# A convolution and mixture-of-experts block: tokens transposed in another order, and the last pair loaded and stored in pieces

### What does this kernel compute?

```python
x = x + conv_block(_ln_c(x))            # sign-activated 3x3 and 1x1 convolutions, BN, RPReLU
t = _to_tokens(x)                       # (32, 3136, 64)
# ffn: layer norm, gate, argmax over E=8 experts
idx = argmax(softmax(h @ gate_w + gate_b)); prb = its probability
hmid = relu(buf @ w1[e] + b1[e])        # D=64 -> F=256
y    = hmid @ w2[e] + b2[e]             # F=256 -> 64
t = t + nan_to_num(y[token] * (prb * kept))
x = _from_tokens(t, x)                  # back to (32, 64, 56, 56)
```

### What does the change do?

- Partition p of the token tile now takes token pairs p, p + 112, p + 224, ... instead of 28 consecutive ones. A transposed group of four then stands for 448 adjoining columns of the image, so that the add reads the bank and reads and writes RX without a stride.
- The block of the last pair (15) goes to a third part of RX and is loaded right after that of pair 14, ahead of the store of pair 13.
- The tokens of pair 15 are loaded by seven DMAs, one for each group, each with a semaphore of its own.
- Pairs 14 and 15 are stored by ScalarE's queue, one DMA of 224 KB for each group as soon as it is added.

```diff
--- before.py
+++ after.py
@@ -104,7 +104,7 @@
     PJ = 28
     PP = HW // PJ
     NG3 = PJ // GROUP
-    done_v = done_pairs.rearrange("(n p j) c -> n p j c", p=PP, j=PJ)
+    done_v = done_pairs.rearrange("(n j p) c -> n p j c", p=PP, j=PJ)
 
     ctx = ExitStack()
     with ctx:
@@ -311,6 +311,7 @@
         s_c3 = sem("images_copied")
         s_past = sem("waits_passed")
         s_out = [sem("out_even_stored"), sem("out_odd_stored")]
+        s_last = [sem(f"last_tokens_loaded_{g}") for g in range(NG3)]
 
         block = ctx.enter_context(nc.Block())
 
@@ -383,6 +384,10 @@
         def hidden(q):
 
             return (bank[2][:, 0:SUPER], bank[3][:, 0:SUPER], bank[2][:, SUPER:2 * SUPER], bank[4][:, 0:SUPER])[q]
+
+        def image_at(q):
+
+            return 2 * HW if q == PAIRS - 1 else q % 2 * HW
 
         def image_bank(odd, g):
 
@@ -548,7 +553,8 @@
                 if isinstance(q, int) and q == 0:
                     for j in range(NCH):
                         sp.wait_ge(s_x2s[j], 16 * PAIRS)
-                sp.dma_start(RX[:, odd * HW:odd * HW + HW], x2d[ds(q, 1)].rearrange("a p m -> (a p) m")).then_inc(s_rx[odd], 16)
+                at = image_at(q) if isinstance(q, int) else odd * HW
+                sp.dma_start(RX[:, at:at + HW], x2d[ds(q, 1)].rearrange("a p m -> (a p) m")).then_inc(s_rx[odd], 16)
             load(Pair(1, 1))
             for k in (2, 3):
 
@@ -654,15 +660,16 @@
             super_tiles(sp, LOAD_AT + ROUNDS * SIDE, NSUP, super_tile)
             load3(q, 0)
             reload(q, 0)
+            load_block(q + 1, 1)
             store3(q - 1, 1)
             for u in range(RING):
                 sp.wait_ge(s_back[u], 16 * SUB * len(range(u, NSUP, RING)))
-            load3(q + 1, 1)
-            reload(q + 1, 1)
-            store3(q, 0)
-            store3(q + 1, 1)
+            last_tokens = done_v[ds(q + 1, 1)].rearrange("a p j c -> (a p) j c")
+            for g in range(NG3):
+                j = slice(g * GROUP, (g + 1) * GROUP)
+                sp.dma_start(T3(1).rearrange("p (j c) -> p j c", c=P)[:, j, :], last_tokens[:, j, :]).then_inc(s_last[g], 16)
             for k in range(2):
-                sp.wait_ge(s_out[k], 16 * PAIRS // 2)
+                sp.wait_ge(s_out[k], 16 * (PAIRS // 2 - 1 + NG3))
 
 
         @block.tensor
@@ -847,7 +854,9 @@
             super_pass(0, 0, 0, l2=False, back=False)
             super_pass(1, 1, 0, back=False)
             def image_group(q, odd, g):
-                if g == 0:
+                if isinstance(q, int) and q == PAIRS - 1:
+                    pe.wait_ge(s_last[g], 16)
+                elif g == 0:
                     wait(pe, s_in3[odd], (q - odd) * 8 + 16)
                 wait(pe, s_c3, q * NG3 + g - 1)
                 for j in range(GROUP):
@@ -998,6 +1007,11 @@
             super_pass(NSUP, NSUP % RING, t=False, h=False)
             super_pass(NSUP + 1, (NSUP + 1) % RING, t=False, h=False, y=False)
             super_pass(NSUP + 2, (NSUP + 2) % RING, t=False, h=False, y=False)
+            for q in range(2 * ROUNDS, PAIRS):
+                for g in range(NG3):
+                    m = slice(g * GROUP * PP, (g + 1) * GROUP * PP)
+                    act.wait_ge(s_c3, q * NG3 + g + 1)
+                    act.dma_start(out_v[q, :, m], RX[:, image_at(q) + m.start:image_at(q) + m.stop]).then_inc(s_out[q % 2], 16)
 
 
         @block.vector
@@ -1323,8 +1337,9 @@
                 if g == 0:
                     wait_apart(dve, s_rx[odd], (q - odd) * 8 + 16)
                 wait(dve, s_t3, q * NG3 + g + 1)
-                part = RX[:, odd * HW:odd * HW + HW].rearrange("p (t j) -> p j t", j=PJ)[:, g * GROUP:(g + 1) * GROUP, :]
-                V.scalar_tensor_tensor(out=part, in0=image_bank(odd, g)[:, 0:GROUP * PP].rearrange("p (j t) -> p j t", t=PP),
+                at = image_at(q) + g * GROUP * PP
+                part = RX[:, at:at + GROUP * PP]
+                V.scalar_tensor_tensor(out=part, in0=image_bank(odd, g)[:, 0:GROUP * PP],
                                        scalar=col(CB), in1=part, op0=ALU.add, op1=ALU.add).then_inc(s_c3, 1)
             for j in range(NCH):
                 dve.wait_ge(s_x2s[j], 16 * PAIRS)
```

### What does the profiler show before the change?

The page is one execution under the profiler, slowest core; times in us unless marked ns, Lnnn a source line. Parts: engine busy times, 40 slices in busy tenths (PEclk is TensorE's granted clock), DMA queues, the critical chain, the costliest instruction groups (busy, mean ns, idle before and its releaser), DMA issues.

```text
span 1786.1 us, 39937 instructions
## 1 busy us (share of the span) xinstructions
PE 1555.6 (87%) x10341; PEld 842.5 (47%) x10341; DVE 1466.2 (82%) x3641; ACT 1235.2 (69%) x4066; POOL 1051.2 (59%) x1052
## 2 busy tenths in 40 slices
PE   7998898988989889888640799999999999999994
PEld 2343444433444334444330455556666666666662
DVE  4589879888898888988871488889999999999995
ACT  4888877787877788776640577776666676767661
POOL 3115655766667656676667266666565665656652
PEclk9999989899999899997855799999999999999996
DMA  9346866766447853444422877788999999998995
GB/s 252 79 108 152 183 162 140 186 146 171 137 119 173 149 149 114 111 120 113 119 77 77 256 198 197 200 235 252 289 288 306 311 308 297 306 309 280 298 303 207
DMA packets 302218, 351.75 MB, mean 197 GB/s; under 512 B 48452, under 2 KB 252452, under 8 KB 295940
## 3 DMA queue, kind: packets, MB, share of 16 engines
q1 hardware_dynamic: 260644, 264.23, 53.6%
q0 software_dynamic: 41120, 85.81, 15.2%
q10 hardware_dynamic: 320, 0.33, 0.1%
HBM read 179.70 MB, written 180.01 MB: 201 GB/s over the span
## 4 chain that ended last, share of the span: by engine, by line
PE 48%; DVE 21%; issue 13%; POOL 8%; ACT 6%; DMA 2%; SPq 1%; ACTq 0%; POOLq 0%; DVEq 0%
PE bank L826 10%; PE bank L836 10%; PE bank L817 5%; POOL pairs_by_group L492 5%; PE bank L735 4%; PE bank L844 3%; DVE ROWS L1327 3%; PE bank L697 3%; PE bank L794 3%; POOL X L486 3%; PE bank L745 2%; PE bank L768 2%; DVE X L1298 1%; DVE N L1318 1%; ACT SQR L960 1%
## 5 line engine op out<-in xcount | busy, mean ns | idle before, releaser
L492 POOL DMA_INDIRECT pairs_by_group<-ROWS,idx x400 | 434.4, 1086 | 119.5 <-issue 113.5
L524 POOL DMA_INDIRECT results_by_pair<-X,PAIRNO x310 | 307.7, 993 | 219.4 <-PE bank L817 127.3
L980 ACT ACTIVATE X<-bank,X 128x256 f32<-128x256 f32 x693 | 283.3, 471 | 59.5 <-PE bank L826 59.5
L486 POOL TENSOR_TENSOR X<-Z,X 128x448 f32 (+1 forms) x112 | 139.9, 1250 | 253.6 <-DVE Z L1273 234.9
L826 PE MATMUL bank<-X 64*128 64x256 f32 x1848 | 263.3, 403 | 9.1 <-DVE X L1298 5.2
L836 PE MATMUL bank<-X 128*64 128x256 f32 x1848 | 250.6, 392 | 1.0 <-DVE X L1298 1.0
L735 PE MATMUL bank<-S,WB 128*128 128x448 bf16 x1008 | 230.7, 377 | 0.0
L973 ACT ACTIVATE X<-bank 128x256 f32<-128x256 f32 x231 | 88.6, 383 | 196.8 <-PE bank L817 196.8
L524 POOL DMA_INDIRECT results_by_pair<-S,PAIRNO x152 | 153.5, 1010 | 97.3 <-PE bank L817 70.6
L817 PE MATMUL bank<-ident,X 128*64 128x128 f32 x1848 | 153.4, 287 | 57.2 <-DMA X<-weights_by_group 56.6
L826 PEld LDWEIGHTS bank<-X 64*128 64x128 f32 x1848 | 163.2, 187 | 59.0 <-issue 47.6
(11 more groups left out here) (213 smaller groups left out, 3042.3 us busy)
## 6 DMA issues: line engine op xcount, KB each, us to landing
X<-weights_by_group SPq DMA_DIRECT2D x231, 258.5 KB
X<-pairs_by_group SPq DMA_DIRECT2D x231, 134.0 KB
pairs_by_group<-PAD SPq DMA_DIRECT2D x15, 1742.0 KB
X<-in_x_dram SPq DMA_DIRECT2D x16, 1568.0 KB, 7.9
block_output<-X SPq DMA_DIRECT2D x112, 224.0 KB, 2.1
ROWS<-block_output SPq DMA_DIRECT2D x16, 1568.0 KB
Z<-results_by_pair SPq DMA_DIRECT2D x16, 1568.0 KB
out_dram<-ROWS SPq DMA_DIRECT2D x16, 1568.0 KB
```

The source lines that it names most:

```text
L486: pool.tensor_tensor(X2[:, j * CW:(j + 1) * CW], Z[:, p.z(j * CW)], X[:, p.x(j * CW, CW)], ALU.add).then_inc(s_x2, 1)
L492: pool.indirect_dma_start(rows, bass.IndirectOffsetOnAxis(ap=idx[0:m, p.odd, k:k + 1], axis=0), ROWS[0:m, p.odd, k, :], None).then_inc(s_s ...
L524: pool.indirect_dma_start(done, bass.IndirectOffsetOnAxis(ap=PAIRNO[:, u, j:j + 1], axis=0), RES[u][:, j, :], None,).then_inc(s_back[u], 16)
L980: last = A(HB[:, ring % 2, q, :], hidden(q), ACT.Relu, bias=WR[:, ring, at:at + 1])
```

### How fast was the old version?

| | |
|---|---|
| time, median of 3 (lowest to highest) | 1794.47 us (1794.18 to 1803.57) |
| the profiled execution: time, span | 1788.05 us, 1786.1 us |
| PE, DVE, ACT, POOL busy over the span | 87%, 82%, 69%, 59% |
| 1200 to 1700 us: PE busy / DVE busy / DMA share / GB/s | 98 to 99% / 91 to 92% / 0.87 to 0.97 / 263 to 309, granted clock 1.00 |
| 1754 to 1787 us | PE 11.66 us, DVE 14.42 us busy, granted clock 0.51 |
| GB/s in 1764 to 1768, 1768 to 1773, 1776 to 1780.6, 1780.6 to 1786.1 us | 281, 393, 0, 292 |

### What did the forecast say?

Bounds: the serial string of loads, groups and last store at the end, and TensorE, 98 to 99% busy, in the stage. 1794.5 - 12 (end) - 6 (stage) = 1776.5 us, range 1769 to 1784.

### Did it help?

Faster: a run takes 1.4% less time than it did.

The changed kernel takes 1773.62 us (median of 4, 1772.25 to 1778.19) against 1797.41 us for the kernel before in the same runs (1794.18 to 1803.57): ratio 0.9862, 95% interval 0.9838 to 0.9886.

The account below looks back on a forecast made before the run.

Parts of the forecast that it names:

- 12 us off the end: End of the last stage: block loaded early, tokens and stores in pieces; last add about 1771, end near 1774 us.
- TensorE's transposes at 1.2 GHz set the pace at the end: Last pair's groups at the end: transposes, still 1.02 us a group, set the pace, last add at about 1771 us.
- 6 us off the stage: Stage over the blocks: add falls from 1049 to 677 ns, freeing 36 us of VectorE in 98 adds; counted 6 us.
- TensorE is 98 to 99% busy, so freeing VectorE gives little: Stage over the blocks: TensorE's idle time before the first hidden product is only 9.1 us, 5.2 of it behind VectorE.
- The add without its stride takes what another VectorE operation on adjoining elements took, 677 ns: Add in the stage: 1049 ns becomes 677 ns, as for the same kind and size of operation on adjoining elements.
- The slower end, token rows fetched 112 pairs apart take longer: Stage: token fetches twice as long, 15 loads delaying weight loads about 2 us each; about 1812 us; slower 0.03.

### Why was the prediction right, and where its sum was short?

Forecast were 1776.5 us and a range of 1769 to 1784; measured are 1773.62 us against 1797.41, ratio 0.9862 (0.9838 to 0.9886). The forecast took 18 us off 1794.5, the measured gain is 23.8 us. That the two times are only 2.9 us apart is in part luck: the kernel before came out 2.9 us slower beside the changed one than the 1794.5 that the sum started from. The main cause is twofold, in nearly equal parts: the stage over the expert blocks became 11.4 us shorter (745.9 to 734.5 us between its first and last row transposes), because VectorE's add without a stride takes 677 instead of 1049 ns in 98 passes in which VectorE set the pace; and from the landing of the last scattered results to the end it is 14.5 us instead of 26.7, because the last pair's block no longer is loaded there, its tokens are worked on as they land, and the stores go out in pieces.

- **12 us off the end: right, for the reason given.** The prediction had the last add near 1771 and the end near 1774 in the old time scale, where the last results land at 1759.36; that is 14.6 us after the landing, and 14.5 were measured. That it fits to 0.1 us is luck, since two misses cancel: the last add ended 12.1 us after the landing instead of 11.6, and the last store took 2.4 us instead of 3. Within the first, the third piece of the tokens was in use only 6.6 us after the landing, while the groups behind it took 0.9 us each and not 1.02. Each part was needed. With the changed kernel's block put back behind the token loads, the stretch was 22.4 us; with the tokens in one load, 19.3; with pairs 14 and 15 stored whole, 20.7. The last costs more than the longer last store alone (5.7 us from last add to end, 2.4 changed): the third group of transposes waited until 9.6 us after the landing, against 6.6, while the whole store of pair 14 was under way beside the token loads.
- **TensorE's transposes at 1.2 GHz set the pace at the end: half right.** The granted clock was 0.50 there, and from the third group on TensorE worked without a wait, two groups in 1.83 us. Before that, the groups waited for their tokens. The clock was hardly a bound of its own: with useless products that kept it at 2.4 GHz a group's transposes took 0.4 to 0.6 us, and the last add still ended 11.4 to 11.6 us after the first token load was issued, against 11.9; with the smaller number of such products the fourth group waited for its tokens until 7.6 us after that issue. The DMA engines were busy then (share 1.05 from 1762 to 1766 us in the changed kernel, at 291 GB/s). The Trainium skill (TensorE: Matmul & The Clock Gate, What's actually happening) gives 1.2 GHz for an array that has been idle and 2.4 GHz for one that has been busy; the traces agree with the two levels, 0.50 when changed and 1.00 with the useless products.
- **6 us off the stage: the right cause, but the term was too small.** The prediction took TensorE's idle time before the first hidden product in the expert blocks, 9.1 us in all, and counted the 5.2 us put down to VectorE and little more. What the runs showed is 11.4 us. With the shorter add put alone into the kernel before the stage took 734.4 us, with the new order of the loads alone 745.7. All of the idle time was VectorE's in the end, also the 2.8 us that the profile put down to ScalarE: with the short add, alone or with the whole change, that idle time is 0.0. The reading that gives the right size was in the trace: in most passes VectorE's adds start 3.54 us apart, while TensorE's transposes for them still start 3.42 us apart in some of them; 98 times the difference is 11.8 us. A third value fits: with one more VectorE operation before each add the adds were 3.50 us apart and the stage took 740.7 us, where 734.5 + 98 x 0.08 = 742.3 would follow. Even the whole idle time would have been the better count: in four kernels it showed 80 to 87% of what the stage lost.
- **TensorE is 98 to 99% busy, so freeing VectorE gives little: a misleading bound.** From 1200 to 1740 us, the stretch with adds, TensorE was busy 531.6 of 540 us before and 540.0 after. The missing 1.6% is 8.4 of the 11.4 us; the profile doesn't show the other 3 as idle time.
- **The add without its stride takes what another VectorE operation on adjoining elements took, 677 ns: exact.** The 112 adds took 677 ns on average (672 to 687).
- **The slower end, token rows fetched 112 pairs apart take longer: not so.** With that order alone the ratio was 1.0002 (0.9984 to 1.0021), the stage took 745.7 us against 745.9, and in the end the first add could run 12.26 us after the issue of the block behind the tokens, against 12.31.

### What carries over to other kernels?

Where two engines are both nearly full, compare the work of each in one turn of the loop, by the starts of the same instruction in the timeline, and not by the part of the idle time that the profile puts down to one releaser: 0.12 us per turn was hidden in a share of 98%, and over 98 passes it was 11.4 us. At the end of a kernel, load ahead what doesn't depend on the last results, cut the dependent load and the stores into the same pieces, and do all of it: each part undone cost 5 to 8 us of a gain of 12. Choose the order of a transposition so that the elementwise operation behind it runs over adjoining elements; the DMA that gathers rows of 512 B took as long here with the rows of a partition 112 KiB apart as with 1 KiB (ratio 1.0002).

### What did the runs show of the hardware beyond that?

- An add of 448 float32 columns with a 112 B stride on the second operand and on the output takes 1049 ns, without one 677 ns. A stride of 80 B on one side only lasts longer, not shorter: 1132 ns when only the read has it, 1141 ns when only the write has it. The Trainium skill (Vector Engine (DVE) Microarchitecture Reference, Measured stream behaviour on trn2) says that read and write penalties only partly add, and that small steps cost more than large ones. These numbers don't speak against either (455 or 464 ns more for one side at 80 B, 372 ns more for both at 112 B), but side and step were changed together, so no run here shows the one or the other by itself.
- The recorded duration isn't what the next instruction waits for. VectorE's next operation starts 1.05 us after the start of an add with the strided read and 0.95 us after one with the strided write, though the two last the same within 9 ns; the stage was 757.7 and 742.1 us. With the stride of 112 B on both sides (1049 ns) it starts 0.95 us after, without a stride (677 ns) 0.59 us.
- The convolution stage varies by up to 11.6 us from one profiled execution to another, on several chips (992.6 to 1004.2 us until the first row transpose), in kernels with identical instructions there, while the stage behind it repeats closely (734.3 to 734.5 us in seven of the eight kernels whose VectorE had no more than the short add to do, 735.2 in the eighth, with the block loaded late). Its cause was not looked for. For a change of 1% two profiles have to be compared stretch by stretch.
